# VectorE's comparison of parts and first one-hot of a block issued at the head of each group

### What does this kernel compute?

```python
def _edge_weights(edge_attr, w1, b1, w2, b2):
    h = jax.nn.relu(edge_attr @ w1 + b1)
    return h @ w2 + b2

w = _edge_weights(edge_attr, fc0_w1, fc0_b1, fc0_w2, fc0_b2)
wa = w[:, :NS * NS].reshape(E, NS, NS)        # NS = 16
wb = w[:, NS * NS:].reshape(E, NS, NV)        # NV = 4
x = node_attr[dst]
msg_s = jnp.einsum('ei,eij->ej', x, wa) * inv
msg_v = jnp.einsum('ei,eij,ec->ejc', x, wb, sh1) * inv
msg = jnp.concatenate([msg_s, msg_v.reshape(E, NV * 3)], axis=-1)
out = _seg_mean(msg, src, N)                  # mean over the edges of each source node
...
# second layer: three dense-weight graph convolutions, which need the same edge list
agg = jax.ops.segment_sum(norm[:, None] * h[row], col, num_segments=N)
```

### Which lines change?

VectorE's two calls that begin a block of the count, `pair_parts` and the first `pair_keys`, stood after the second sum of a group and before the scaling of its messages. They now stand at the head of the group, before the two multiplications. Every instruction, its operands and its waits stay as they were; the other three `pair_keys` stay at the end of the group.

```diff
--- before.py
+++ after.py
@@ -1466,6 +1466,8 @@
                             v.wait_ge(landed[slot], 16 * T * (turn - 1))
                         nc.vector.tensor_reduce(msg[:, slot, PARITIES[n], 0:nout], prod[:, PARITIES[n], :, :], AX.X, ALU.add).then_inc(sums, 1)
 
+                    pair_parts(s, j, half, odd)
+                    pair_keys(s, j, odd, 0)
                     multiply(0)
                     multiply(1)
                     locate(s, j, 1, (0,))
@@ -1473,8 +1475,6 @@
                     add_up(0)
                     locate(s, j, 1, (1,))
                     add_up(1)
-                    pair_parts(s, j, half, odd)
-                    pair_keys(s, j, odd, 0)
                     v.wait_ge(unit_in[slot], 16 * turn)
                     v.wait_ge(sums, (g + 1) * 2)
                     nc.vector.tensor_tensor(msg[:, slot, :, nout:nout + NV * NC].rearrange("p t (i c) -> p t i c", c=NC),
```

### Where does the old version spend its time?

The page is one execution under the profiler, slowest core; times in us unless marked ns, Lnnn a source line. Parts: engine busy times, 40 slices in busy tenths (PEclk is TensorE's granted clock), DMA queues, the critical chain, the costliest instruction groups (busy, mean ns, idle before and its releaser), DMA issues. The chain is left out here.

```text
span 13214.6 us, 242294 instructions
## 1 busy us (share of the span) xinstructions
PE 9589.0 (73%) x53568; PEld 5553.1 (42%) x53568; DVE 8741.4 (66%) x19847; ACT 3642.5 (28%) x9707; POOL 6207.1 (47%) x6306
## 2 busy tenths in 40 slices
PE   2857777777777775558888888888844657998655
PEld 0334444444444444434444444444433334444423
DVE  5947999999999998977777777777778223111211
ACT  1425555555555552012222222222200000000000
POOL 1005777777777773047777777777720000000000
PEclk9957888888888886665555555555555777998776
DMA  5554333333333333311111111111133763553464
GB/s 207 196 149 106 102 97 97 97 97 100 97 97 97 99 98 101 111 52 43 43 44 43 43 44 44 43 44 44 43 99 135 303 271 125 196 195 117 190 262 175
DMA packets 1123552, 1502.68 MB, mean 114 GB/s; under 512 B 476785, under 2 KB 950106, under 8 KB 1069324
## 3 DMA queue, kind: packets, MB, share of 16 engines
q1 hardware_dynamic: 912710, 1365.28, 32.0%
q0 software_dynamic: 210560, 134.55, 3.9%
HBM read 1078.67 MB, written 420.20 MB: 113 GB/s over the span
## 5 line engine op out<-in xcount | busy, mean ns | idle before, releaser
L1264 POOL DMA_INDIRECT table<-send_msg,send_idx x3125 | 3091.6, 989 | 970.1 <-issue 909.6
L808 POOL DMA_INDIRECT table<-send_msg,send_idx x3125 | 2995.8, 959 | 973.5 <-issue 810.8
L844 PE MATMUL send_joined<-fc_w,send_hT 49*128 49x320 f32 x6250 | 2097.6, 733 | 2.9 <-issue 1.4
L1040 DVE TENSOR_REDUCE send_msg<-send_prod 128x32 f32<-128x640 f32 x1250 | 1228.6, 983 | 1090.3 <-DMA table<-send_msg,send_idx 1090.3
L1968 DVE TENSOR_TENSOR aggT<-aggT,dense_bank 128x20 f32 x2400 | 422.0, 176 | 2158.6 <-DVE aggT L1968 1517.7
L1952 PE MATMUL dense_bank<-dense_ring,terms 125*64 125x500 fp8e4 x9600 | 1194.9, 408 | 611.6 <-DVE aggT L1968 582.6
L1302 PE MATMUL send_joined<-send_hot_k,send_hot_p 125*125 125x500 bf16 x5000 | 1494.3, 453 | 50.4 <-DVE send_hot_k L1444 27.8
L844 PEld LDWEIGHTS send_joined<-fc_w,send_hT 49*128 49x128 f32 x6250 | 1099.3, 311 | 501.0 <-issue 438.9
L1444 DVE TENSOR_SCALAR send_hot_k<-iota_k,send_keys 125x1000 bf16<-125x1000 f16 x2500 | 1292.1, 559 | 0.0
L1031 DVE TENSOR_TENSOR send_prod<-send_joined,send_xrow 128x640 f32<-128x640 f32 x1250 | 1235.2, 988 | 40.2 <-PE send_joined L844 5.0
L1302 PEld LDWEIGHTS send_joined<-send_hot_k,send_hot_p 125*125 125x125 bf16 x5000 | 830.4, 167 | 763.0 <-issue 561.4
(11 more groups left out here) (297 smaller groups left out, 12111.6 us busy)
## 6 DMA issues: line engine op xcount, KB each, us to landing
dense_ring<-counts SPq DMA_DIRECT2D x384, 1562.5 KB
counts<-send_stage SPq DMA_DIRECT2D x125, 1250.0 KB
bucket_planes<-table SPq DMA_DIRECT2D x200, 560.0 KB
table<-send_msg,send_idx POOLq DMA_INDIRECT x6250
send_prods<-products SPq DMA_DIRECT2D x3125, 30.6 KB
send_ea<-in_ea_t SPq DMA_DIRECT2D x1250, 72.0 KB
send_ea<-in_ea_t SPq DMA_DIRECT2D x1250, 48.0 KB
table<-blocks_zeros POOLq DMA_DIRECT2D x20, 2800.0 KB
```

Source lines behind the costliest of these rows:

```text
L808: pool.indirect_dma_start(rows, bass.IndirectOffsetOnAxis(ap=idx[:, slot, t:t + 1], axis=0), msg[:, slot, t, at:msgw], None).then_inc(land ...
L844: nc.tensor.matmul(w_ps[:, t, 0:nin * nout], hT[own, slot, t // 2 * P:(t // 2 + 1) * P], w2[own, :], start=True, stop=True).then_inc(w_mad ...
L1040: nc.vector.tensor_reduce(msg[:, slot, LOTS[n], 0:nout], prod[:, LOTS[n], :, :], AX.X, ALU.add).then_inc(sums, 1)
L1264: pool.indirect_dma_start(rows, bass.IndirectOffsetOnAxis(ap=idx[:, slot, t:t + 1], axis=0), msg[:, slot, t, at:msgw], None).then_inc(land ...
```

### How fast was the old version?

| | |
|---|---|
| median of 3 runs | 13208.76 us (13207.81 to 13227.2) |
| profiled execution, its own time | 13216.3 us |
| span of the profile | 13214.6 us |
| busy over the whole span | TensorE 73%, VectorE 66%, GpSimd 47%, ScalarE 28% |
| the first pass, first to last send | 1082.0 to 5125.6 us of the span |
| busy of 500 us in the pass, from 3000 us | VectorE 454.45, GpSimd 382.25, TensorE 380.16, ScalarE 283.68 us |

### What was expected?

The prediction took GpSimd's back-to-back sends to bound the first pass at 6.50 us per group, so earlier messages were worth 0 us. Send lengths might shift 30 us either way; 13,209 us less a few gave 13,205, range 13,165 to 13,240.

### Did it help?

Run time stayed within half a per cent, up by 0.29%.

The changed kernel takes 13249.3 us at the median (13241.45 to 13253.93, 8 runs) against 13208.27 us before: ratio 1.0029, 95% interval 1.0018 to 1.0040. It is slower by 41 us, clear of the spread of the runs and outside the predicted range of 13,165 to 13,240.

What follows compares the result with a forecast made beforehand.

Steps and rivals of the forecast that it cites:

- What sets the pace: First pass: GpSimd's 3125 sends set the pace, 6.50 us per group, practically never waiting for VectorE; earlier messages worth 0 us.
- What the pair fills at the head: Head of VectorE's group: comparison and one-hot fill time waiting for TensorE, 205.0 + 47.0 us over 464 groups, worth 0 us.
- It adds or removes nothing: VectorE's group: the change only moves 0.41 us of comparison and 0.56 us of one-hot, with no work added or removed.
- the size and the sign of the move in the sends: First-pass send lengths: another order may shift part of 94 us either way; 30 us allowed.
- the 30 ns between the sends of the two passes: Sends take 989 ns in the first pass, 959 in the second; if wide one-hots cause this, 94 us hang on it.
- zero: Likeliest shift from send lengths in the first pass: none counted either way, within an allowance of 30 us.
- strongest case to the other side: First pass: each send delayed by another 15 ns, 47 us more, 13,255 us; slower was given 0.13.
- the unbroken run of one-hots: End of VectorE's group: four wide one-hots and the comparison in one run of about 2.6 us delay each send 15 ns.

### Why was the prediction wrong, and what it had right?

**The main cause.** The change made GpSimd's indirect DMAs ("sends") longer. They set the pace of the first pass, 3125 of them back to back, and went from 989 to 1001 ns on average: 35.1 us in all, against 34.7 us by which the pass ends later, 31.3 us more span of the profiled execution and 41 us more median time. Undisturbed, a send takes 958 ns. A long one stood still until an instruction of VectorE was done: 657 of the 659 long sends after the change end either 0.82 to 0.84 us after a wide one-hot (a 125x1000 `tensor_scalar`) or a comparison of parts (a 125x504 `tensor_tensor`), or 0.10 to 0.14 us after a wide one-hot. Sorted by these distances, the time that sends lose to wide one-hots grew from 64.3 to 107.4 us, and the time that they lose to the comparison fell from 32.7 to 25.4 us. That the wide one-hots do it was also tried. When they read their row of indices in five spaced pieces, the mean send was 957 ns in the order of before and 957 ns in the changed order, though a one-hot was running 0.13 us after the start of 1873 sends in the first of these, and one of them was long. For the comparison there is only the fixed distance, as none of these runs put it into another form where it met the sends.

The Trainium skill, SBUF — State Buffer, "Who interferes with whom", has this as a rule: a VectorE instruction in a two-port mode and GpSimd take an exclusive lock on a shared pair of ports, the later one is blocked until the other is done, and a DMA issued from GpSimd is held because its descriptors can't be written. This trace agrees for the sends that are held, which end at fixed distances from the ends of the one-hots; but 677 of the 1496 sends that a one-hot overlapped before were not held. It agrees on the other side too, since the one-hots are also stretched, up to 741 ns at a median of 533 in the changed kernel, and in five pieces they are not (778 to 795 ns). The Trainium skill, Vector Engine (DVE) Microarchitecture Reference, "Performance modes", gives the condition that the form in five pieces breaks: source and destination must both have an even outermost count, or the same one. Five pieces against one run of 1000 took 785 ns at the median instead of 535, and held one send of 3125.

**What sets the pace: right.** The prediction said that GpSimd never waits and that earlier messages are worth nothing. After the change every gap is still 0.3 us and the idle time before the sends is 969.9 us against 970.1. (Its 4061.7 us are not quite the pass, which is 4044.5 us: they hold the wait of 17 us before the first send.)

**What the pair fills at the head: right, and worth nothing.** VectorE's idle time before the multiplications and the placing fell from 252 to 185 us in 3000 us. It ended in no message that GpSimd had been waiting for. The prediction did not have the other side of it: at the head the comparison waits for TensorE's count, 59 times and 29.1 us in the same stretch. No send waits for that either.

**"It adds or removes nothing": wrong in principle, harmless here.** The pair had stood between the second sum and the scaling that depends on it, and covered the wait for that sum. In the kernels with the one-hots in five pieces, where VectorE sets the pace, the changed order cost 0.18 us per group, 114 us of the pass. In the tuned kernel VectorE has that time to spare.

**The step that failed: the size and the sign of the move in the sends.** The prediction saw that the 30 ns between the sends of the two passes, 94 us in all, might hang on how the one-hots fall against them, allowed 30 us either way, and took zero as the likeliest. It was 35 us more. Its own strongest case to the other side, 13,255 us by 15 ns more per send, is nearly what happened (11 ns, 13,249 us). Its reason for that case, the unbroken run of one-hots, is not what counts: with the comparison alone moved the run stays broken into three and one, and the loss to one-hots is 112 us against 64. The prediction also took only the one-hots as holders, while a third of the 98 us was lost to the comparison, which the change moves too. Zero had no trace behind it, and looking back it was not the middle of the outcomes: five other timings of the same work, this change among them, two of them with an added copy of the comparison, which holds sends itself, all gave more excess: 133, 147, 159, 162 and 199 us against 98.

**Who bears a collision.** Fewer sends are held after the change (659 against 820), but each for longer (202 ns against 119). VectorE's share shrank at the same time: its one-hots, beyond 533 ns each, lost 66 us before and 38 us after. Together that is 164 us before and 171 us after. By this sum the collisions as a whole hardly grew; more of them fell on GpSimd, which has no time to spare, and less on VectorE, which has. In the other variants with a larger excess the sum grew as well (178 us with the comparison alone moved, 202 and 240 us with an added copy of the comparison, 260 us with the first one-hot alone moved).

**What stays open.** Which phase the two engines settle into was not derived. With the comparison alone at the head the one-hots come 0.33 us earlier after the placing multiplication, and sends lose 112 us to them instead of 64. A filler, a copy of the comparison that writes to a tile nobody reads, put between the comparison and the one-hots of the order of before makes them come 0.33 us later, and the loss to them is 99 us. But with the comparison at the head and the filler in its old place the one-hots are back at their old distance, and the loss to them is 100 us, not 64; comparison and filler hold sends for another 98 us there. So the distance within VectorE's order alone doesn't settle it; how often VectorE itself waits for TensorE differs too. That it matters where in a send an instruction of VectorE meets it is shown. Which timing is the good one, and why the order of before has it, is not, and neither is why a send that meets a one-hot at such a place is held at some times and not at others.

### What carries over to other kernels?

Where GpSimd issues indirect DMAs back to back and VectorE runs wide one-source instructions, or two-source ones on SBUF, beside it, look at the spread of the length of a send: a minority above a sharp median can be time lost to VectorE (here 98 us of 4044), and any reordering of VectorE may change it; here every other order raised it. Compare the sum of the lengths with a pass that has no such instructions to see how much is at stake, and give the risk as wide a range as that sum. An independent instruction between a result and its use on the same engine is worth keeping where that engine may come to set the pace, and a change is judged by its own stage as well as by the total.

### What did the runs show of the hardware beside that?

The last aggregation, 7 ms behind the first pass, took about 70 us less in three of the programs: that with the one-hot alone moved and the two with an added copy of the comparison. Its VectorE additions from 12240 to 13190 us, before:

```profile
L1968 DVE TENSOR_TENSOR aggT<-aggT,dense_bank 128x20 f32 x800 | 140.7, 176 | 641.6 <-DVE aggT L1968 505.4 <-issue 107.5 <-PE dense_bank L1952 28.8
```

with the one-hot alone moved:

```profile
L1970 DVE TENSOR_TENSOR aggT<-aggT,dense_bank 128x20 f32 x800 | 140.7, 176 | 571.4 <-DVE aggT L1970 530.2 <-PE dense_bank L1954 22.5 <-issue 18.8
```

The additions are the same 800 of 176 ns; 70 us of idle time before them is gone. The time in which VectorE waited for nothing that the profile shows fell by 89 us (107.5 to 18.8), and the time put down to the addition before rose by 25 us. None of the source of that stage was touched. From first to last addition it takes 689 to 690 us in the three programs and 758 to 762 us in the five others. The three have some 620 instructions more in the profile of one execution than the kernel before (242917 and 242919 against 242294), all of them on VectorE; the other changed ones have none or one more. The cause was not tried. The 70 us are twice the effect that was studied here, and would have passed for a gain of the one-hot's move had only the totals been compared.
